# Fixed half blocks of the edge list, with 24 boundary tiles, in a four-layer graph network

### Which function is being tuned?

```
L0: h1 = relu([h[src], h[dst], edge] @ We1 + be1);  m = relu(h1 @ We2 + be2)
    x += h + segment_sum(relu(relu([h[dst], m] @ Wn1 + bn1) @ Wn2 + bn2), dst)
L1: e = elu(s_src[src] + s_tgt[dst]);  alpha = softmax of e over the edges of a dst
    x += segment_sum(alpha * (h @ W)[src], dst)                       (4 heads)
L2: w = exp(leaky_relu(left[src] + right[dst]))
    x += segment_sum(emb[src] * w, dst) / segment_sum(w, dst) + bias  (8 heads)
L3: x += h @ w_self.T, and then out[src] += h[dst] @ weights[type]
```

### Which lines change?

Half blocks now lie at fixed multiples of 256 in the edge order (391 of them, in 196 blocks). A half block is worked for one bin alone; where a bin ends inside it, a further tile of 128 edges that holds the boundary is worked for the other bin (24 such tiles, two to a block, 12 blocks). In mlp, att and rel these 12 blocks stand at every 17th place; in gat they come last. The number of blocks stays 208, and the tiles that are gathered are 2 x 391 + 24 = 806. In the 12 blocks only one tile of each half is gathered, transposed and summed; the mlp matmuls over a whole half block keep their width. Records and words come in bulk loads to fixed places and stay resident, and the gathers take row numbers straight from the records (in rel, from words decoded in bulk).

```diff
-N_HALVES = (N_EDGES + N_BINS * (HALF - 1)) // HALF
 UNROLL = 16
 GROUP = 8
 WIDE = 2 * GROUP
-N_BLOCKS = -(-N_HALVES // (2 * UNROLL)) * UNROLL
+N_FULL = -(-N_EDGES // HALF)
+N_MAIN = -(-N_EDGES // BLOCK)
+N_EXTRA = N_BINS - 1
+N_BLOCKS = N_MAIN + N_EXTRA // 2
 N_HALVES = 2 * N_BLOCKS
-N_POS = N_BLOCKS * BLOCK
+EXTRA = 2 * N_MAIN
+N_POS = N_MAIN * BLOCK
+LAST_RUN = (N_EDGES - (N_FULL - 1) * HALF) // HALF_TILES
+EVERY = N_BLOCKS // (N_EXTRA // 2)
...
+def mixed_order():
+
+
+    main, extra = iter(range(N_MAIN)), iter(range(N_MAIN, N_BLOCKS))
+    return [next(extra if k % EVERY == EVERY - 1 else main) for k in range(N_BLOCKS)]
+
+
+MIXED, IN_TURN = mixed_order(), list(range(N_BLOCKS))
+
+
+def real_halves(o):
+
+    return [h for h in range(2) if o >= N_MAIN or 2 * o + h < N_FULL]
+
+
+def real_tiles(o):
+
+    return [t for t in range(TILES) if t // HALF_TILES in real_halves(o) and (o < N_MAIN or t % HALF_TILES == 0)]
+
+
+def tile_slice(o):
+
+    tiles = real_tiles(o)
+    return slice(0, tiles[-1] + 1, HALF_TILES if o >= N_MAIN else 1)
+
+
+def landed(order, k):
+
+
+    return 16 * sum(len(real_tiles(order[i])) for i in range(k % UNROLL, k + 1, UNROLL))
...
-def pipeline(eng, stages, unroll=UNROLL, lead=0):
+def pipeline(eng, stages, unroll=UNROLL):
 
 
     deepest = max(lag for lag, _ in stages)
-    head = -(-(deepest + unroll) // unroll) * unroll
-    early = [fn for lag, fn in stages if lag < lead]
-    others = [(lag, fn) for lag, fn in stages if lag >= lead]
-
-    def step(k):
+    for step in range(N_BLOCKS + deepest):
         for lag, fn in stages:
-            if 0 <= k - lag < N_BLOCKS:
-                fn(k - lag, (k - lag) // unroll, (k - lag) % unroll)
-
-    laid = 0
-    for j in range(head - lead):
-        while early and laid <= j + min(lead, j // 4):
-            for fn in early:
-                fn(laid, laid // unroll, laid % unroll)
-            laid += 1
-        for lag, fn in others:
-            k = j + lead - lag
-            if k >= 0:
+            k = step - lag
+            if 0 <= k < N_BLOCKS:
...
-def gather_stages(act, gp, rec, words, index, rows, tables, s_ix, s_g, s_tick, s_free, ring=UNROLL):
-
-    per = 16 * TILES * len(rows)
-
-    def lay(k, q, b):
-        ge(act, s_g[b], q * per)
-        for n, w in enumerate(words):
-            ins = act.copy(index[b][:, n, :], rec[:, bass.ds(k * TILES, TILES), w])
-        ins.then_inc(s_ix, 1)
+def gather_stage(gp, offsets, row, table, s_free, s_g, order, ready=None):
+
 
     def gather(k, q, b):
-        ge(gp, s_free, k - (ring - 1))
-        gp.wait_ge(s_ix, k + 1)
-        tick(gp, s_tick)
-        for n in range(len(rows)):
-            for t in range(TILES):
-                gp.indirect_dma_start(rows[n][b][:, t, :], None, tables[n],
-                                      bass.IndirectOffsetOnAxis(index[b][:, n, t:t + 1], axis=0)).then_inc(s_g[b], 16)
-
-    return lay, gather
+        ge(gp, s_free, k - (UNROLL - 1))
+        if ready:
+            ready(k)
+        for t in real_tiles(order[k]):
+            gp.indirect_dma_start(row[b][:, t, :], None, table,
+                                  bass.IndirectOffsetOnAxis(offsets(order[k], t), axis=0)).then_inc(s_g[b], 16)
+
+    return gather
+
+
+def source_of(g, word=0):
+
+    return lambda o, t: g.rec_d[:, o * TILES + t, word:word + 1]
...
+            def load_records(k, dram):
+
+
+                o = MIXED[k]
+                n = 2 * o // CHUNK_H + AHEAD
+                if o < N_MAIN and 2 * o % CHUNK_H == 0 and n < N_CHUNKS:
+                    for to, run in rec_runs(g, dram, *rec_chunk(n)):
+                        sp.dma_start(to, run).then_inc(s_r[n % LAPS], 16)
+                if 2 <= k < 2 + N_BLOCKS - N_MAIN:
+                    extra = N_MAIN + k - 2
+                    for h, start in starts(extra):
+                        at = (2 * extra + h) * HALF_TILES
+                        sp.dma_start(g.rec_d[:, at:at + HALF_TILES, :],
+                                     dram[bass.ds(start, P), :].unsqueeze(1).broadcast_to([P, HALF_TILES, DW])
+                                     ).then_inc(s_x[k - 2], 16)
...
-            lay = gather_stages(act, None, *io)[0]
-
-            def lay_both(k, q, b):
-                ge(act, s_e[b], 16 * TILES * q)
-                act.wait_ge(s_r[b], 32 * (q + 1))
-                lay(k, q, b)
...
-            pipeline(act, [(0, lay_both), (9, turned), (11, h2_relu), (10, h1_relu), (10, em_relu)], lead=6)
+            pipeline(act, [(1, turned), (3, h2_relu), (2, h1_relu), (2, em_relu)])
...
+                pe.wait_ge(s_e[b], landed(MIXED, k))
+                pe.wait_ge(s_g[b], landed(MIXED, k))
                 tick(pe, s_tick)
-                for t in range(TILES):
+                for t in real_tiles(MIXED[k]):
...
                     for n in range(2):
+                        if n * HALF_TILES + t not in real_tiles(MIXED[k]):
+                            continue
...
+                tiles = real_tiles(MIXED[k])
+                for t in tiles:
                     mm = pe.matmul(half_sum(p_sum, t // HALF_TILES, D + 1), hot[b % RING][:, t, :], nm[b % 2][:, t, :],
-                                   start=(t % HALF_TILES == 0), stop=(t % HALF_TILES == HALF_TILES - 1))
+                                   start=(t % HALF_TILES == 0), stop=(t % HALF_TILES == 1 or t + 1 not in tiles))
...
+            pipeline(gp, [(0, gather_stage(gp, lambda o, t: g.index[:, o * TILES + t:o * TILES + t + 1], row, g.tab3, s_sum,
+                                           s_g, MIXED, lambda k: gp.wait_ge(s_ix, decoded(MIXED[k]))))])
...
-            def decode(k, q, b):
-
-                v.wait_ge(s_word[b], 32 * (q + 1))
-                ge(v, s_g[b], 16 * TILES * q)
-                v.tensor_scalar(index[b][:, 0, :], word[b][:], INDEX_BIT, 0xFFFF, ALU.logical_shift_right,
-                                ALU.bitwise_and).then_inc(s_ix, 1)
-                ge(v, s_hot, k - 1)
-                v.tensor_single_scalar(node_i[b % 2][:], word[b][:], KEY_BIT, ALU.logical_shift_right).then_inc(s_node, 1)
-                v.wait_ge(s_node, k + 1)
-                shift = g.shift_s[:, bass.ds(2 * k, 2)].unsqueeze(2).broadcast_to([P, 2, HALF_TILES])
-                v.tensor_tensor(local[b % 2][:].rearrange("p (h t) -> p h t", h=2),
-                                node_i[b % 2][:].rearrange("p (h t) -> p h t", h=2), shift, ALU.add).then_inc(s_loc, 1)
-
-            def make_hot(k, q, b):
-                ge(v, s_sum, k - (UNROLL - 1))
-                v.wait_ge(s_loc, k + 1)
-                v.tensor_tensor(hot[b][:], iota.unsqueeze(1).broadcast_to([P, TILES, P]),
-                                local[b % 2][:].unsqueeze(2).broadcast_to([P, TILES, P]),
-                                ALU.is_equal).then_inc(s_hot, 1)
...
+                v.tensor_scalar(g.index[:, tiles], g.word[:, tiles], INDEX_BIT, 0xFFFF, ALU.logical_shift_right,
+                                ALU.bitwise_and).then_inc(s_ix, 1)
+                v.tensor_single_scalar(number[:, tiles], g.word[:, tiles], KEY_BIT, ALU.logical_shift_right).then_inc(s_node, 1)
...
+            pipeline(gp, [(0, gather_stage(gp, source_of(g), flat, g.tab1, s_sum, s_g, IN_TURN))])
```

More of the change, by code:

```diff
@@ L229, in block_tables @@
     yield v.sem_inc(s_row, 1)
-    yield
-    yield
+    yield ch.do(v.tensor_copy(sort.blocks_i[:], sort.upto[:]))
+    tile = sort.blocks_i[:, 0:N_EXTRA]
+    yield ch.do(v.tensor_single_scalar(tile, tile, P.bit_length() - 1, ALU.logical_shift_right))
     v.wait_ge(s_col, 1)
[L233 to L237, removed]
@@ new lines, in block_tables @@
+    yield ch.do(v.tensor_scalar(starts[:], sort.start_f[0:1, :], float(P), float(N_EDGES - P), ALU.mult, ALU.min))
+    yield ch.do(v.tensor_single_scalar(tile, tile, 1, ALU.bitwise_and))
+    yield ch.do(v.tensor_copy(sort.odd[:], tile))
+    yield v.tensor_tensor(bins_f[:, EXTRA:N_HALVES], g.iota_blocks[:, 0:N_EXTRA], sort.odd[:], ALU.add)
+    v.wait_ge(s_tab, 1)
+    yield ch.do(v.tensor_single_scalar(bins_f[:, 0:EXTRA], sort.p_pos[:, 0:EXTRA], float(N_BINS - 1), ALU.min))
+    yield ch.do(v.tensor_copy(bins_i[:], bins_f[0:1, :]))
@@ L525, in sum_bins, with rec_runs, rec_chunk @@
         mm.then_inc(s_pos, 1)
-def as_blocks(rec_dram):
-    return rec_dram.rearrange("(k p t) w -> p k (t w)", p=P, t=HALF_TILES)
+def rec_runs(g, dram, first, last):
+    n = min(last, N_FULL - 1)
+    parts = [(g.rec_d[:, 2 * first:2 * n, :].rearrange("p (k t) w -> p k (t w)", t=HALF_TILES),
+              dram[first * HALF:n * HALF, :].rearrange("(k p t) w -> p k (t w)", p=P, t=HALF_TILES))]
+    if last >= N_FULL:
+        parts.append((g.rec_d[0:LAST_RUN, 2 * n:2 * N_FULL, :].rearrange("p t w -> p (t w)"),
+                      dram[n * HALF:N_EDGES, :].rearrange("(p t) w -> p (t w)", t=HALF_TILES)))
+    return parts
+CHUNK_H, AHEAD, LAPS = 8, 3, 8
+N_CHUNKS = EXTRA // CHUNK_H
+LAST_LAP = (N_CHUNKS - 1) // LAPS + 2
+def rec_chunk(n):
```

(146 more changed lines are left out.)

373 lines of the change are left out of this document (193 added, 180 removed).

### What does the profiler show before the change?

The page is one execution under the profiler, slowest core; times in us unless marked ns, Lnnn a source line. Parts: engine busy times, 40 slices in busy tenths (PEclk is TensorE's granted clock), DMA queues, the critical chain, the costliest instruction groups (busy, mean ns, idle before and its releaser), DMA issues. The chain is left out here.

```text
span 4593.8 us, 71888 instructions
## 1 busy us (share of the span) xinstructions
PE 3084.3 (67%) x17574; PEld 2391.6 (52%) x17574; DVE 2581.8 (56%) x8745; ACT 1334.2 (29%) x4695; POOL 3221.3 (70%) x3364
## 2 busy tenths in 40 slices
PE   3999999999344454454558888889878444444443
PEld 2555555555234444444448887878764333333333
DVE  6687777766446676666756666666556222222220
ACT  4444444444344554455532221222213000000000
POOL 4777777776477777777437777777751777777776
PEclk8999999999655555555555555555559555555555
DMA  4655555552334444444312233332225222222222
GB/s 93 117 109 93 94 93 93 95 92 41 98 97 106 110 109 106 106 107 107 57 51 65 69 74 81 79 87 61 56 51 229 54 53 53 53 53 53 54 53 61
DMA packets 490202, 381.05 MB, mean 83 GB/s; under 512 B 307232, under 2 KB 442186, under 8 KB 486459
## 3 DMA queue, kind: packets, MB, share of 16 engines
q0 software_dynamic: 106496, 184.24, 18.5%
q1 hardware_dynamic: 323384, 191.68, 17.1%
q10 hardware_dynamic: 59904, 0.45, 0.7%
HBM read 327.50 MB, written 33.83 MB: 79 GB/s over the span
## 5 line engine op out<-in xcount | busy, mean ns | idle before, releaser
L1185 POOL DMA_INDIRECT rel_row<-tab,rel_index x832 | 785.0, 944 | 378.8 <-issue 252.1
L1185 POOL DMA_INDIRECT mlp_row<-tab,mlp_index x832 | 810.4, 974 | 307.5 <-issue 227.7
L1185 POOL DMA_INDIRECT att_row<-tab,att_index x832 | 803.0, 965 | 264.0 <-issue 249.3
L1185 POOL DMA_INDIRECT gat_row<-tab,gat_index x832 | 801.7, 964 | 265.6 <-issue 231.0
L1556 PE MATMUL rel_ps_acc<-rel_row,rel_hot 128*128 128x128 f32 x1664 | 429.9, 440 | 608.1 <-DMA rel_row<-tab,rel_index 605.7
L1556 PEld LDWEIGHTS rel_ps_acc<-rel_row,rel_hot 128*128 128x128 f32 x1664 | 369.6, 327 | 668.3 <-issue 668.3
L1810 PE MATMUL gat_ps_sum<-gat_row,gat_hot 128*128 128x136 f32 x1664 | 416.7, 427 | 275.6 <-DVE gat_row L1875 253.4
L2011 PE MATMUL att_ps_sum<-att_row,att_hot 128*128 128x136 f32 x1664 | 440.4, 444 | 126.0 <-DVE acc L1497 122.0
L1810 PEld LDWEIGHTS gat_ps_sum<-gat_row,gat_hot 128*128 128x128 f32 x1664 | 361.5, 311 | 298.8 <-issue 279.8
L2011 PEld LDWEIGHTS att_ps_sum<-att_row,att_hot 128*128 128x128 f32 x1664 | 378.7, 324 | 195.6 <-DVE acc L1497 190.5
L2003 PEld LDWEIGHTS att_ps_t<-att_tgt,att_hot_t 128*128 128x128 f32 x1664 | 371.2, 325 | 0.3 <-ACT att_hot_t L1980 0.2
(11 more groups left out here) (279 smaller groups left out, 5834.8 us busy)
## 6 DMA issues: line engine op xcount, KB each, us to landing
mlp_aim<-in_dst SPq DMA_DIRECT2D x416, 128.0 KB
gat_aim<-in_dst SPq DMA_DIRECT2D x416, 128.0 KB
mlp_row<-in_edge_attr SPq DMA_DIRECT2D x416, 64.0 KB
tab<-n_stage SPq DMA_DIRECT2D x25, 1024.0 KB
mlp_row<-tab,mlp_index POOLq DMA_INDIRECT x832
gat_row<-tab,gat_index POOLq DMA_INDIRECT x832
att_row<-tab,att_index POOLq DMA_INDIRECT x832
rel_row<-tab,rel_index POOLq DMA_INDIRECT x832
```

Of the source, the lines that this page charges most:

```text
L1185: gp.indirect_dma_start(rows[n][b][:, t, :], None, tables[n], bass.IndirectOffsetOnAxis(index[b][:, n, t:t + 1], axis=0)).then_inc(s_g[b], 16)
```

### How long did it take before?

| | |
|---|---|
| time, median of 3 | 4601.86 us (4600.25 to 4603.82) |
| profiled execution | 4595.51 us, span 4593.8 us, mean granted clock 0.655 |
| PE busy | 3084.3 us (67%) |
| DVE busy | 2581.8 us (56%) |
| ACT busy | 1334.2 us (29%) |
| POOL busy | 3221.3 us (70%) |

### What did the forecast say?

GpSimd's gathers were taken to bound gat, att and rel, TensorE to bound mlp. Savings of 33 + 32 + 28 + 15 + 8 = 116 us gave 4486 us, between 4462 and 4515 us.

### What happened to the run time?

Run time went down by 2.6%.

The changed kernel takes 4483.53 us (median of 8 runs, 4480.37 to 4487.99) beside 4601.39 us of the kernel before on the same chip: a ratio of 0.9744, 95% interval 0.9733 to 0.9755, or 118 us less.

What follows compares the result with a forecast made beforehand.

Steps and rivals of the forecast that it cites:

- five terms: Whole kernel: att 33, rel 32, gat 28, mlp 15 and stage starts 8 us, 116 us in all.
- Mlp was to give 15 us: Mlp's 12 boundary blocks and half-empty last block: halved sum, transposes and node-message matmul save 1.2 us a block, 15 us.
- TensorE sets the pace: Mlp: with all rows landed TensorE needs 5.09 us a block, 1.27 us a tile, so fewer gathers give nothing.
- Rel was to give 32 us: Rel stage: 26 of 832 gathers fewer, at 1.25 us each, give back 32 us.
- Att was to give 33: Att stage: 26 of 832 gathers fewer, at 1.27 us each, give back 33 us.
- every gather keeps its pace: Gathers on GpSimd: those left still go at 1.27 us in gat and att, 1.25 us in rel.
- Gat was to give 28 us: Gat stage: at most 33 us from fewer gathers, 28 kept, as short blocks come last and VectorE's remaining work grows.
- The starts and ends of the stages were to give 8 us: Four stage starts: row numbers already resident save 2 us each, 8 us.
- The strongest way to the other side: Gathers with row numbers 16 bytes apart, or meeting bulk loads, take 50 ns longer: 161 us, about 4645 us; slower had 0.04.

### Why was the prediction right?

The forecast was 4486 us (4462 to 4515), and the changed kernel took 4483.5. The mechanism was right, the closeness of the total in part luck: of its five terms two came out short, by 7 and 17 us, and one came out nearly three times as large.

**The main cause is the count of gathers.** In gat, att and rel GpSimd issues one indirect gather for each tile of 128 edges at a nearly fixed pace, and the change needs 806 of them a stage in place of 832. With nothing done to the kernel before but leaving 26 gathers out of each stage it took 4508.8 us beside 4603.6, 95 of the 118 us; with 24 gathers a stage put back into the changed kernel it took 4573.7. In the two profiled spans, which lie 107.8 us apart, the gathers of the three stages take 76.8 us less. The resident records and words, the dropped copies and the bulk loads make the smaller part: they did not change a gather (a median of 944 ns before and after, with 0.30 us ahead of each), the stretches around the stages give 23.5 of the 107.8 us, and 4 to 5 more lie in the first blocks of mlp.

**Mlp was to give 15 us, by TensorE's shorter work alone. It gave 15.6, but not for that reason alone.** The forecast halved three groups of matmuls in 12 boundary blocks and the half-empty last one, and put that at 1.2 us a block. By their rows these blocks give 0.89 us each, about 11 us. The other 4 to 5 us lie in the first blocks of the stage. There TensorE stood for 7.61 us in the kernel before. The profile names no releaser, but the matmul that ended it began as the relu that it reads was done, and ScalarE had stood 9.91 us ahead of that relu, at a copy of row numbers whose records had not landed:

```profile
133.36 0.29 ACT L1176 COPY mlp_index<-rec_d 128x4 int32<-128x4 int32 x2 [9.91 <-DMA rec_d<-edges_dram]
...
134.31 0.37 ACT L1308 ACTIVATE mlp_h<-mlp_ps_h 64x256 f32<-64x256 f32 x1
```

```profile
134.78 1.22 PE L1375 MATMUL mlp_ps_em<-mlp_h,we 32*128 32x256 f32 x4 [7.61 <-issue]
```

The changed kernel has no such copies; in the same blocks TensorE stood 3.9 us, for rows. The forecast also said that TensorE sets the pace, so that fewer gathers alone would not help mlp. That held: with gathers left out of the kernel before, the last sum did not come sooner (1162.8 us, 1160.6 before), and in the changed kernel narrower matmuls for the boundary blocks took some 13 us off. But GpSimd is close behind: with 24 gathers put back into the changed kernel mlp gave only 4.3 us in place of 15.6, since TensorE then waited for rows. Shorter matmuls alone would not have brought the gain.

**Rel was to give 32 us and gave 32.6. Att was to give 33 and gave 25.6.** The step that failed for att is that every gather keeps its pace. Gathers over 1 us cost 23.5 us above the median in the changed att stage and 16.6 before (92 such gathers before, 102 after), which is the 7 us that are missing. In the three other kernels with fixed half blocks it is 21.8 to 26.9 us, in the kernel before with gathers left out 19.6. All of the 102 run beside work that VectorE does in att for the stage behind it: 86 beside the sorting of rel's words, 16 beside the combining of rel's weights and the build of att's one-hot matrix together. The longest, from the timelines of POOL and DVE in the changed kernel:

```profile
2562.71 1.71 POOL L1224 DMA_INDIRECT att_row<-tab,rec_d  x1 [0.30 <-issue]
```

```profile
2562.33 1.28 DVE L457 SCALAR_TENSOR_TENSOR words<-words_in,turn_sign,H 128x1024 f32<-128x1024 f32 x1
2563.53 0.69 DVE L2190 TENSOR_TENSOR att_hot<-att_ps_iota,rec_d 128x512 f32<-128x512 f32 x1
```

Gathers that meet both a sorting step and a one-hot build are 104 in either kernel, but they cost 11.7 us above the median before and 17.4 after. Why they meet worse was not tried.

**Gat was to give 28 us and gave 10.5, and the reason given was half right.** The forecast said that the 12 short blocks at the end of the stage leave VectorE with work, so that the part behind the last gather grows. The short blocks did cost time, but in the gathers themselves: GpSimd ran 16 blocks ahead, and all 16 buffers were still in use (a full ring). From its timeline in the changed kernel:

```profile
2186.74 0.94 POOL L1224 DMA_INDIRECT gat_row<-tab,rec_d  x1 [1.52 <-PE gat_ps_sum L1948]
...
2191.64 0.94 POOL L1224 DMA_INDIRECT gat_row<-tab,rec_d  x1 [2.72 <-PE gat_ps_sum L1948]
...
2197.74 0.94 POOL L1224 DMA_INDIRECT gat_row<-tab,rec_d  x1 [3.14 <-PE gat_ps_sum L1948]
...
2204.48 0.94 POOL L1224 DMA_INDIRECT gat_row<-tab,rec_d  x1 [1.98 <-PE gat_ps_sum L1948]
```

Nine such waits near the end take 11 us beyond the usual 0.30. With the short blocks spread over the stage the gathers took 12.7 us less. The tail grew by 8.8 us, from 74.5 to 83.3, and it stayed at 83.0 with the short blocks spread and at 83.0 with every gather of the last blocks put back (2239.7 to 2322.68). So its growth does not come from short gathers at the end. What is left is work that the change added there, which the forecast had not counted; no run took it out. The largest wait in it is in VectorE's timeline:

```profile
2241.37 0.19 DVE L2045 TENSOR_TENSOR gat_least<-gat_sums,gat_begun 128x32 f32<-128x32 f32 x1 [5.35 <-ACT gat_begun L1892]
```

and in ScalarE's, which it waits for:

```profile
2236.72 4.62 ACT L1892 ACTIVATE gat_begun<-H,gat_fresh 128x4 f32 x24 [3.76 <-DVE H L2026]
```

Before the first boundary tile can be scanned, ScalarE brings 24 running maxima from the main blocks, one small instruction each, and VectorE stands for 5.35 us.

**The starts and ends of the stages were to give 8 us and gave 23.5**, the sum of the stretches around the stages in the two profiled spans (6.6 + 4.8 + 2.5 + 7.9 + 1.7). The forecast had put 2 us to each of four starts. Most of what was not foreseen lies in three places. The first mlp gather came 6.6 us sooner; GpSimd had waited 54.22 us for ScalarE's first row numbers before it, and waits 47.55 us for SyncE now. Mlp's first sum came 4.8 us sooner behind it (1.4 to 5.1 us in the four kernels with fixed half blocks), and one reason is that ScalarE no longer copies row numbers ahead of its other work: TensorE's wait for ScalarE's first relu fell from 5.20 to 0.57 us. At the start of mlp before, ScalarE's timeline read:

```profile
86.00 0.29 ACT L1176 COPY mlp_index<-rec_d 128x4 int32<-128x4 int32 x2 [4.47 <-DMA rec_d<-edges_dram]
89.25 0.29 ACT L1176 COPY mlp_index<-rec_d 128x4 int32<-128x4 int32 x2 [2.95 <-DMA rec_d<-edges_dram]
89.45 0.57 ACT L1303 COPY mlp_row_t<-mlp_ps_row 96x512 f32<-96x512 f32 x1
89.93 0.38 ACT L1308 ACTIVATE mlp_h<-mlp_ps_h 64x256 f32<-64x256 f32 x1
```

The first relu stood behind copies for later blocks, each of which waited for records to land. And from the last att gather to the first of rel the time fell by 7.9 us. Of these, 3.4 lie between the first work of VectorE in rel and that gather (4.0 us before, 0.7 after), as the first words are already there:

```profile
3540.36 0.17 DVE L1574 TENSOR_SCALAR rel_index<-rel_word 128x4 int32<-128x4 int32 x1 [2.76 <-DMA rel_word<-words_dram]
```

The rest lies ahead of it and was not taken apart. So the total was met with two terms missed on opposite sides: gat and att gave 25 us less than the forecast, starts and ends 15 us more. Added up from the profiled spans the gain is 108 us, 8 less than forecast; the medians, by which the forecast is measured, lie 118 us apart.

**The strongest way to the other side**, a dearer gather from row numbers 16 bytes apart, did not come about: the median is 944 ns in both kernels.

### What carries over to other kernels?

Where one engine issues a fixed-price instruction for each tile, count the instructions, and multiply by the pace from first to last start, not by the busy time: 1.25 us, of which 0.94 are busy. Then ask of every stage whether that engine ends last there; in mlp the same saving was worth nothing to the kernel before, as the pace of TensorE with rows at hand, 5.09 us a block, already showed. Where two engines go at nearly the same pace, as there (1.28 us a gather beside 1.27 us a tile), a gain needs both of them shortened: with TensorE's work cut and the gathers left, 4.3 of 15.6 us remained. Short work is better spread over a pipeline than put at its end, where in gat it met a full ring and cost 11 us of waits; what must be ready before it starts can stand open there as a wait, of 5.35 us in gat.

### What did the runs show of the hardware?

A gather of 128 rows costs GpSimd 0.94 us and 0.30 us of issue in all four stages, with rows of 32 floats (mlp) and of 136 (gat, att); in gat the rows landed 2.6 us (median) after the issue. The busy time is thus not the time of the data. The Trainium skill says so too (Perfetto Trace Analysis, DMA Instruction — SWDGE (GPSIMD)): the end that the profiler reports for such a DMA is that of writing descriptors, not of moving data. The trace here agrees, with 0.94 us of busy time beside 2.6 us to landing.

The longer gathers of att fall together with work of VectorE. Laid over each other (overlaps of 20 ns and more), the two timelines of the changed kernel show that 351 of the 806 gathers ran beside no sorting step, no step of rel's weights and no one-hot build, 135 beside a one-hot build alone and 47 beside a weight step alone: none of these was over 1 us. Of 112 beside a sorting step alone 23 were, of 104 beside a sorting step and a one-hot build 62, and of 56 beside a weight step and a one-hot build 16. In the kernel before the picture is the same (0 of 365, 138 and 51, then 26 of 117, 56 of 104, 10 of 56). In rel, where a build of the same 512 columns runs beside the gathers and nothing is sorted, none took over 0.970 us. So the one-hot build alone does not lengthen a gather. The Trainium skill names a shared way (GPSIMD Engine Reference, Key points): GpSimd shares its SBUF interfaces with VectorE and contends with VectorE's instructions in a 2-port performance mode or with two inputs in SBUF. The trace agrees in part: the build reads one of its inputs from PSUM and costs a gather nothing alone, and the sorting steps with two inputs in SBUF are among those beside which the long ones lie; but the weight steps also have both inputs in SBUF, and alone they cost nothing. No run here took it apart.
